# Expert stage of a two-layer transformer kernel: the column of expert weights copied out of the gathered rows by ScalarE

**Profile.** How to read it: one execution, slowest core, us unless ns; L and a number is a source line. 1 busy time by engine, 2 the same in 40 slices (tenths; PEclk the granted TensorE clock), 3 DMA queues, 4 the chain that set the end, 5 groups by cost and what they waited for, 6 DMA issues and landing times. The chain is left out here.

```text
span 2846.7 us, 48635 instructions
## 1 busy us (share of the span) xinstructions
PE 2595.4 (91%) x17264; PEld 2091.8 (73%) x17291; DVE 1696.1 (60%) x3810; ACT 1291.0 (45%) x3417; POOL 854.9 (30%) x852
## 2 busy tenths in 40 slices
PE   7899986799999899998999999999999994699895
PEld 5666754699998688887888888888888873355552
DVE  6767687834344766665766666666666657322221
ACT  4777776322223444444655555555555542121221
POOL 3344322000000555554322222222222220344443
PEclk9999998899999999999999999999999996899997
DMA  3110022300012555557512421421241158599976
GB/s 138 45 46 24 20 72 64 102 31 16 31 38 91 180 193 189 178 186 239 179 46 79 148 72 53 145 66 40 82 127 45 45 149 277 164 298 284 300 182 113
DMA packets 227279, 340.07 MB, mean 119 GB/s; under 512 B 24800, under 2 KB 111200, under 8 KB 226528
## 3 DMA queue, kind: packets, MB, share of 16 engines
q1 hardware_dynamic: 209728, 293.56, 32.4%
q0 software_dynamic: 14912, 39.85, 6.7%
q10 hardware_dynamic: 2400, 3.55, 0.4%
HBM read 230.56 MB, written 110.53 MB: 120 GB/s over the span
## 5 line engine op out<-in xcount | busy, mean ns | idle before, releaser
L2069 POOL TENSOR_SCALAR a_prob<-a_prob,a_rinv 128x640 f32<-128x640 f32 (+3 forms) x256 | 253.0, 988 | 742.5 <-DVE a_rinv L2231 742.5
L2221 DVE TENSOR_REDUCE a_mx<-a_s_ps 128x1 f32<-128x640 f32 (+3 forms) x256 | 262.2, 1024 | 248.3 <-PE a_s_ps L2141 242.3
L2093 ACT ACTIVATE a_probT<-a_t_ps 128x512 fp32r<-128x512 f32 (+3 forms) x512 | 237.2, 516 | 348.2 <-PE a_t_ps L2149 348.1
L2237 DVE TENSOR_TENSOR a_probT<-a_t_ps,a_probT 128x512 fp32r<-128x512 f32 (+3 forms) x512 | 276.7, 582 | 45.2 <-ACT a_probT L2093 44.4
L2084 ACT ACTIVATE a_prob<-a_s_ps,a_nb,a_rs 128x640 f32<-128x640 f32 (+3 forms) x256 | 268.0, 1047 | 9.7 <-DVE a_nb L2222 9.7
L137 PE MATMUL a_o_ps<-a_probT,a_v 128*128 128x256 f32 x832 | 244.4, 294 | 0.0
L138 PE MATMUL a_o_ps<-a_probT,a_v 128*128 128x256 f32 x832 | 232.7, 280 | 0.0
L139 PE MATMUL a_o_ps<-a_probT,a_v 128*128 128x256 f32 x832 | 232.3, 279 | 0.0
L2149 PE MATMUL a_t_ps<-kept_ident,a_prob 128*128 128x128 f32 x1664 | 225.2, 274 | 2.7 <-POOL a_prob L2069 2.7
L2149 PEld LDWEIGHTS a_t_ps<-kept_ident,a_prob 128*128 128x128 f32 x1664 | 194.4, 141 | 25.6 <-POOL a_prob L2069 3.3
L736 PE MATMUL a_bank<-kept_ident,a_prob 128*128 128x128 f32 x1024 | 161.5, 286 | 42.2 <-ACT a_prob L580 33.2
(11 more groups left out here) (307 smaller groups left out, 7084.8 us busy)
## 6 DMA issues: line engine op xcount, KB each, us to landing
expert_ring<-in_w_gate SPq DMA_DIRECT2D x64, 384.0 KB, 5.5
expert_ring<-in_w_up SPq DMA_DIRECT2D x64, 384.0 KB, 6.8
expert_ring<-in_w_down SPq DMA_DIRECT2D x64, 384.0 KB, 9.2
l_q_hi<-p_turned SPq DMA_DIRECT2D x64, 256.0 KB, 2.4
l_q_lo<-p_turned SPq DMA_DIRECT2D x64, 256.0 KB, 2.1
h_split<-l_q_hi SPq DMA_DIRECT2D x62, 256.0 KB, 3.1
h_split<-l_q_lo SPq DMA_DIRECT2D x62, 256.0 KB, 3.8
l_v_hi<-p_vs SPq DMA_DIRECT2D x32, 256.0 KB, 2.3
```

The costliest lines, as they stand in the source:

```text
L2069: pool.tensor_scalar(prob[:, k % 4, 0:w], prob[:, k % 4, 0:w], rinv[:, k % 4:k % 4 + 1], 1.0, ALU.mult, ALU.mult).then_inc(s["weighted"], 1)
L2093: act.activation(probT[0][:, pair % 2, i * 4:i * 4 + n, k % 2], t_ps[i][:, 0:n * P].rearrange("p (m n) -> p m n", n=P), ACT.Copy).then_inc ...
L2221: step(dve.tensor_reduce(mx[:, k % 4:k % 4 + 1], s_ps[:, k % 2, 0:w], AX.X, ALU.max))
L2237: dve.tensor_tensor(probT[1][:, pair % 2, i * 4:i * 4 + n, k % 2], t_ps[i][:, 0:n * P].rearrange("p (m n) -> p m n", n=P), probT[0][:, pai ...
```

**Starting point.**

| what | value |
| --- | --- |
| time, median of 3 runs | 2859.92 us (2855.34 to 2863.37) |
| span of the profiled execution | 2846.7 us |
| expert stage, first gather to the end | 2435 to 2846 us of the span |
| PE busy, whole span | 2595.4 us (91%) |
| POOL busy, whole span | 854.9 us (30%) |
| stretch 2461 to 2725 us, 45 gathers: queue q1 (weights) | 52.90 MB, 62.5% of 16 DMA engines |
| same stretch: queue q0 (gathers, adding transfers) | 24.64 MB, 42.2% |
| same stretch: both together, the rate | mean 294 GB/s |
| same stretch: weight loads, issue to landing (gate, up, down) | 5.4, 6.7, 9.2 us |
| stretch 2735 to 2810 us, no weight loads: rate | mean 100 GB/s |
| same stretch: gathers, adding transfers, to landing | 3.6, 4.7 to 4.9 us |
| PE busy, 2646 to 2725 us and 2725 to 2812 us | 71.88 of 79 us, 84.45 of 87 us |

**Reference program.**

```python
# B*S = 2048 tokens, h = 512, E = 64 experts, CAP = 128, F = 192
buf = jnp.zeros((E * CAP + 1, h), xf.dtype).at[dest].set(xf[slot_token])
xb = buf[:E * CAP].reshape(E, CAP, h)
gate = jnp.einsum('ech,ehf->ecf', xb, w_gate)
up = jnp.einsum('ech,ehf->ecf', xb, w_up)
hmid = jax.nn.silu(gate) * up
yb = jnp.einsum('ecf,efh->ech', hmid, w_down).reshape(E * CAP, h)
yb = jnp.concatenate([yb, jnp.zeros((1, h), yb.dtype)], axis=0)
slot_out = yb[dest] * topk_w.reshape(-1)[:, None].astype(yb.dtype)
out = jnp.zeros((T, h), yb.dtype).at[slot_token].add(slot_out)
```

**Patch.** After the copy of the turned rows of expert e, ScalarE copies the column of that expert's weights (128x1) out of the gathered rows into a tile of its own, `share`, and VectorE scales with that. A gather into a buffer now waits for the turn of the rows that were in it and for that copy, and no longer for the scaling. Six gathers are issued ahead of the first expert's scaling, instead of four; after that GpSimd issues the adding transfer of expert e first and then the gather of expert e+6, instead of the gather of expert e+4 and then the adding transfer of e. There are still four buffers.

```diff
+        share = sb("share", [P, E], F32)
...
                 def gather(e):
                     if e < E:
+                        if e >= AHEAD:
+                            pool.wait_ge(s["x_turned"], e - AHEAD + 1)
+                            pool.wait_ge(s["share_kept"], e - AHEAD + 1)
                         pool.indirect_dma_start(xg[:, e % AHEAD], None, table[:],
                                                 bass.IndirectOffsetOnAxis(ap=slots[:, e:e + 1], axis=0),
                                                 bounds_check=OUT_ROWS - 1, compute_op=ALU.bypass).then_inc(gathered[e % AHEAD], 16)
-                for e in range(AHEAD):
+                for e in range(AHEAD + 2):
                     gather(e)
                 for e in range(E):
                     pool.wait_ge(s["scaled"], e + 1)
-                    gather(e + AHEAD)
                     if e >= 2:
                         pool.wait_ge(scattered[e % 2], 16 * (e // 2))
                     pool.indirect_dma_start((out, second)[e % 2][:], ...).then_inc(scattered[e % 2], 16)
+                    gather(e + AHEAD + 2)
...
                         act.activation(xT[:, e % 2], x_ps[e % 2][:], ACT.Copy).then_inc(s["x_copied"], 1)
+                        act.wait_ge(gathered[e % AHEAD], 16 * (e // AHEAD + 1))
+                        act.activation(share[:, e:e + 1], xg[:, e % AHEAD, D + e:D + e + 1], ACT.Copy).then_inc(s["share_kept"], 1)
...
-                    dve.tensor_scalar(yw[:, e % AHEAD], y_ps[e % 2][:], xg[:, e % AHEAD, D + e:D + e + 1], None, ALU.mult).then_inc(s["scaled"], 1)
+                    dve.wait_ge(s["share_kept"], e + 1)
+                    dve.tensor_scalar(yw[:, e % AHEAD], y_ps[e % 2][:], share[:, e:e + 1], None, ALU.mult).then_inc(s["scaled"], 1)
```

More of the change, by code:

```diff
@@ L2614, in experts @@
         y_ps = [ps(f"y_ps{i}", [P, D], F32) for i in range(2)]
-        names = ("x_turned x_copied gu_done tanhed h_begun h_made h_turned h_copied y_done scaled")
+        names = ("x_turned x_copied share_kept gu_done tanhed h_begun h_made h_turned h_copied y_done scaled")
         s = {n: sem(n) for n in names.split()}
```

**Effect.** Faster: a run takes 1.1% less time than it did.

The kernel after takes 2827.98 us (median of 4 runs, 2824.21 to 2831.78) against 2857.63 us before (4 runs, 2854.67 to 2863.37): a ratio of 0.9894, with an interval of 0.9876 to 0.9912, about 30 us or 1.1%. The profiled execution took 2826.44 us.

What follows compares the result with a forecast made beforehand. Bound during weight loads: the gather loop, then TensorE. From 28 us (45 experts, 5.87 to 5.25 us each) and 24.7 us of gather waits, it took 26 us off, nothing elsewhere: 2834 us, between 2827 and 2851, faster at 0.86.

Steps and rivals of the forecast that it cites:

- The bound: Expert stage during weight loads: a loop through the gather, 11.59 us per two experts; afterwards TensorE at 5.25 us an expert.
- The sum: Expert stage: 45 experts at 5.25 instead of 5.87 us save 28 us; gather waits give 24.7; 26 taken, nothing elsewhere.
- What was said to be free: ScalarE's copy and its wait lie off the path; same-parity adding transfers, at least 8.4 us apart, stay under 10.5 us.
- The loads: Weight loads in the expert stage fall behind, needing about 330 GB/s instead of 294; the ring holds 17 experts of slack.
- The strongest other side: Full DMA engines: adding transfers over 11.7 us per expert pair set the pace, about 2864 us; no change 0.09, slower 0.05.

**Why the prediction was right.**

**The bound.** The prediction said that while weights load, a loop sets the pace: the scaling releases a gather that is needed two experts later, 11.6 us a turn, against TensorE's 5.25 us an expert. That was right as a description of the waits. It was only half of the cause. Without weight loads the unchanged kernel took 2824 us, with no change to its loop, as gathers then landed in 3.6 us instead of 7.4. The loop was too long because the weight loads kept the DMA engines full.

**The sum.** It took 26 us off: 28 us from 5.87 and 5.25 us an expert over 45 experts, and 24.7 us from TensorE's waits for gathers. The measured difference was 30 us, 30.3 from the first expert's scaling to the last's in the traces. TensorE's waits gave 26.4 us over the whole stage; the 24.7 ended with the stretch at 2725 us, and two more waits came behind it, 1.6 us. What was missing is a term of 3.4 us, put at nothing in the sum: behind two waits of about 2 us TensorE ran a down product at 1.2 instead of 2.4 GHz (3.58 instead of 1.88 us), and in the new kernel the granted clock was 1.00 throughout. This term took the time to 1 us above the lower end of the range. That the sum of these terms fits so well is in part luck: another trace of a kernel with the old loop took 8.6 us more over the same scalings. By the Trainium skill, "TensorE: Matmul & The Clock Gate", section "HAM oscillation — how this bites in real kernels", waits for a DMA throttle the array's clock; the trace agrees in kind, but only two of the old kernel's waits did so, and waits of 2.25 and 2.52 us in another run (old distance, adding transfer first) were followed by down products at full clock, 1.88 us.

**What was said to be free is free.** ScalarE's copy alone, with the old release of buffers, took 2861.4 us against 2860.7 for the kernel before. The order of gather and adding transfer on GpSimd didn't matter at the new distance either: with the gather first the kernel took 2829.3 us. The adding transfers did stay under TensorE's pace, but the margin was thinner than told: they took 8.7 to 9.0 us and not 8.4, and a chain of them costs another 0.9 us a link, so 9.6 to 9.9 us of the 10.5. With each waiting for the one just before it, the kernel took 2927 us.

**The loads.** The prediction said in one clause that loads would fall behind and that the ring has slack for it. This clause carries the whole result. (The slack is 15 experts and not 17: a load is released by the down product of e-17 and needed behind that of e-2.) With each load of the new kernel held back until 4 experts ahead of its use, it took 2859.4 us, as the kernel before. The same edit left the kernel before at 2857.5 us. With 10 experts it took 2836.7 us, with waits for weights only from 2722 us on, once the lag had used up the slack. So the main cause, outright: the DMA engines moved 294 GB/s in the old kernel and 297 in the new one. At TensorE's pace this stretch asks for about 1.72 MB in 5.25 us, or 328 GB/s, more than either moved. In the old kernel the shortage fell on gathers, which TensorE needs within two experts, so it waited for them again and again (26.4 us more than in the new kernel). In the new one gathers are issued four experts ahead of their use and the shortage falls on the weight loads, which lag up to 52 us, about 10 experts, into a ring that allows 15. The work is not done faster; it is the transfer with slack that waits. The rate also went where there was demand, as queue q0's part rose from 93 to 104 GB/s (24.64 and 27.54 MB in 264 us) while loads, at 20.8 to 25.0 us to landing, were always under way on q1. That fits the Trainium skill, "DMA: Bandwidth & Descriptors", section "Queues, rings and completion order", by which each DMA engine takes turns between the queues that have work. No run here tests that rule by itself.

**The strongest other side.** The prediction feared that full engines would slow the gathers and adding transfers until nothing was won. They did slow, gathers from 7.4 to 8.9 us, but both stayed under what their distances allow. The gain is bounded from another side: 47 loads took 294 us from the first issue (2461) to the last landing (about 2755), 6.26 us each. That is 1.0 us an expert more than TensorE's 5.25, so by estimate some 25 experts more would use up the rest of the ring, and TensorE would then wait for weights. This was not run.

**Who needs the copy.** Six buffers and no copy took 2829.3 us, three buffers with the copy 2830.6. What counts is how far ahead a gather is issued: with five ahead 2833.8 us, and with four, released by the scaling, 2860.7.

**What to carry to other kernels.**

Where several streams share full DMA engines, ask which one can be late: issue the stream with a short deadline further ahead, and let the one with a deep buffer take the lag. Check it by taking the slack away, not only by lengthening the distance, and count the lag from the event that releases a transfer, not from its issue. Where a buffer is held only for a small part of it, copying that part out buys distance for 0.2 us on an idle engine; a further buffer does the same where there is room.

**What the runs showed of the hardware that was not expected.**

A transfer's time from issue to landing is elastic under full engines here, and not a constant to put into a loop. A gather took 3.6 us without weight loads, 6.0 with its issue 1.9 us later in each turn, 7.4 in the kernel before and 8.9 in the kernel after. So a change that lengthened the loop by 1.9 us cost 9 us in all where 24 to 44 were expected.

SyncE's queue backs up when its transfers lag: the issue of one load, 0.34 to 0.43 us in the kernel before, took up to 5.98 us in the kernel after, and the last load was issued 25 us after its release. From 20 to 25 us to landing thus stand for 52 us of lag.

Two waits of TensorE of 2.13 and 1.81 us were each followed by a down product at half clock, while waits of 1.86 us in the same kernel and of 2.25 and 2.52 us in the kernel with only the order changed were not. What decides it was not tried.
